# Attention stage: order and row length of the stack transfers, elu in maximum form, key copy on ScalarE

**Profile.** One profiled execution on the slowest core, in us unless ns is written; L12 is line 12 of the kernel. 1 busy time (PEld: TensorE's weight loads), 2 busy tenths in 40 slices (PEclk: granted clock), 3 DMA queues, 4 the chain that ended last, 5 costly groups with the idle time before them and its releaser, 6 DMA issues. The chain is left out here.

```text
span 3290.1 us, 61308 instructions
## 1 busy us (share of the span) xinstructions
PE 2665.8 (81%) x17584; PEld 2081.2 (63%) x17584; DVE 1547.8 (47%) x4231; ACT 1164.8 (35%) x2964; POOL 1130.0 (34%) x1180
## 2 busy tenths in 40 slices
PE   2899989999899879852555999689998647999977
PEld 1566666666666668751333878556666635999955
DVE  2466676676767510275111333376664621233333
ACT  1355544554455322220111666421121312444411
POOL 2222332233223100013775121476661156122265
PEclk9778897898889889855666999899999568999978
DMA  4664466455645243221222333211110411111123
GB/s 112 127 111 88 100 134 111 96 110 114 127 90 99 36 169 145 77 68 46 65 65 64 113 115 114 85 49 43 41 36 1 100 47 55 48 50 50 51 59 95
DMA packets 202907, 272.10 MB, mean 83 GB/s; under 512 B 38482, under 2 KB 181053, under 8 KB 197525
## 3 DMA queue, kind: packets, MB, share of 16 engines
q1 hardware_dynamic: 175062, 221.80, 28.9%
q0 software_dynamic: 27648, 47.90, 5.1%
HBM read 161.66 MB, written 107.84 MB: 82 GB/s over the span
## 5 line engine op out<-in xcount | busy, mean ns | idle before, releaser
L595 ACT ACTIVATE a_P<-a_S,a_nmax 108x171 f32<-108x171 f32 (+1 forms) x576 | 192.6, 389 | 110.4 <-DVE a_nmax L587 108.6
L587 DVE TENSOR_REDUCE a_nmax<-a_S 108x2 f32<-108x342 f32 (+1 forms) x288 | 132.8, 465 | 193.2 <-PE a_S L575 183.1
L2082 POOL DMA_INDIRECT h_rows<-e_ys,h_pst x192 | 196.8, 1025 | 57.3 <-issue 56.7
L1659 POOL DMA_INDIRECT e_xs<-e0s_xst,e0s_pst x192 | 189.9, 989 | 64.5 <-issue 64.5
L617 ACT COPY a_PT<-a_T 108x342 f32<-108x342 f32 (+1 forms) x288 | 119.0, 413 | 150.9 <-PE a_T L607 79.1
L401 POOL TENSOR_TENSOR a_rstd<-a_spread_v,a_half 108x6 f32<-108x6 f32 x16 | 21.4, 1336 | 431.3 <-DVE a_spread_v L395 431.3
L1874 POOL COPY e1x_w2b<-e_w 128x576 f32 x88 | 73.0, 830 | 280.7 <-PE e1x_y L1904 268.6
L446 PE MATMUL a_A<-a_xnT,a_w_qk 96*96 96x324 f32 x512 | 163.2, 465 | 6.2 <-DVE a_q2T L535 4.2
L572 PE MATMUL a_S<-a_window,a_identb 108*108 108x342 bf16 (+1 forms) x288 | 113.2, 394 | 47.3 <-issue 19.3
L1874 POOL COPY e0x_w2b<-e_w 128x192 f32 x177 | 61.8, 349 | 246.5 <-PE e0x_y L1904 245.2
L1897 DVE TENSOR_TENSOR e1x_hid<-e1x_gate,e1x_silu 128x384 f32<-128x384 f32 x88 | 49.1, 558 | 203.2 <-PE e1x_gate L1884 203.2
(11 more groups left out here) (385 smaller groups left out, 6795.4 us busy)
## 6 DMA issues: line engine op xcount, KB each, us to landing
a_stack<-a_parts_dram SPq DMA_DIRECT2D x384, 121.5 KB, 7.9
a_xin<-x SPq DMA_DIRECT2D x32, 1176.0 KB
a_parts_dram<-a_parts SPq DMA_DIRECT2D x64, 364.5 KB, 3.8
e_xs<-m_zeros SPq DMA_DIRECT2D x16, 1062.0 KB, 5.3
e0x_xb<-e_xs SPq DMA_DIRECT2D x177, 96.0 KB, 1.9
e_ys<-e0x_yo SPq DMA_DIRECT2D x177, 96.0 KB, 1.6
e_xs<-m_zeros SPq DMA_DIRECT2D x16, 528.0 KB, 5.9
e1x_xb<-e_xs SPq DMA_DIRECT2D x88, 96.0 KB, 1.9
```

Of the source, the lines that this page charges most:

```text
L587: dve.tensor_reduce(nmax[:, u % 3, :], Sb[u % 2][0:TC, 0:2 * w].rearrange("p (e k) -> p e k", e=2), AX.X, ALU.max, negate=True).then_inc(n ...
L595: ins = act.activation(P[u % 3][:, e, KW - w:KW], Sb[u % 2][0:TC, e * w:(e + 1) * w], ACT.Exp, bias=nmax[:, u % 3, e:e + 1])
L1659: pool.indirect_dma_start(out=mx.xs, out_offset=bass.IndirectOffsetOnAxis(ap=pst[p][:, c, k:k + 1], axis=0), in_=xst[p][:, c, :], in_offse ...
L2082: pool.indirect_dma_start(out=rows[:, c, k, :], out_offset=None, in_=mx.ys, in_offset=bass.IndirectOffsetOnAxis(ap=pst[:, c, k:k + 1], axi ...
```

**Timings so far.**

| | before |
|---|---|
| time, median of 3 (lowest to highest) | 3278.05 us (3276.49 to 3284.83) |
| the profiled execution: time / span | 3291.88 us / 3290.1 us |
| attention stage (0 to 1133 us): PE busy | 983.77 us |
| attention stage: DVE / ACT / POOL busy | 744.85 / 528.57 / 322.70 us |
| attention stage: granted TensorE clock | 0.86 of full speed |
| rest of the span (2157 us): PE busy, clock | 1682.08 us, 0.85 |
| stack transfers: count, size, median time from issue to landing | 384, 121.5 KB, 7.9 us |

**Reference program.**

```python
qkv = (xn @ attn_qkv_w + attn_qkv_b).reshape(B, L, 3, H, E)
scores = jnp.einsum('bhqe,bhke->bhqk', q, k) * scale
attn = softmax(where(mask, -10000.0, scores)); ao = einsum('bhqk,bhke->bhqe', attn, v)
q2, k2, v2 = jnp.split(xn @ ssm_qkv_w + ssm_qkv_b, 3, axis=-1)
q2 = elu(q2) + (1.0 + 0.0001);  k2 = elu(k2) + (1.0 + 0.0001)
kv_cumsum = cumsum(einsum('blhe,blhf->blhef', k2, v2), axis=1);  k_cumsum = cumsum(k2, axis=1)
so = einsum('blhe,blhef->blhf', q2 * scale, kv_cumsum) / (einsum('blhe,blhe->blh', q2 * scale, k_cumsum) + 0.0001)
```

**Modification.** Four things change together.

- SyncE issues the stacks 0 and 1 of b + 1 ahead of image load 1 of b + 2. VectorE begins to read image load 1 one slot later.
- On the host the 96 columns of each half of the query and key weights are reordered, so that a partition number is (element, head) and not (head, element). The source of a stack piece is then one contiguous run of 6 x 648 bf16 (7,776 bytes) per partition, where it was six of 648 (1,296 bytes). Pieces whose parts follow one another go in one transfer: a key stack takes 3 transfers in place of 6.
- elu in maximum form: elu(y) + 1.0001 is computed as max(y + 1.0001, min(exp(y), 1) + 0.0001), a tensor_scalar in SBUF and then one operation on PSUM, where it was max(y + 0.0001, 0.0001) from PSUM and then an addition in SBUF.
- The bias copy of the key from PSUM goes from VectorE to ScalarE (slot 13 both times).

```diff
+    RUNS_Q, RUNS_K = (1, 1, 1, 1, 1, 1), (3, 2, 1)
-        def k_dve(dve, b):
+        def k_act(act, b):
-                a_done(dve.tensor_scalar(kT[:, k, :], Ab[j % 2][0:HD, 0:L], vec(KB)[:, k:k + 1], None, ALU.add), j)
+                a_done(act.activation(kT[:, k, :], Ab[j % 2][0:HD, 0:L], ACT.Identity, bias=vec(KB)[:, k:k + 1]), j)
...
-                for n, part in enumerate(STACK_K if t % 2 else STACK_Q):
-                    sp.dma_start(stack[t][n * HE:(n + 1) * HE, :, :, :].rearrange("p g k l -> p g (k l)"),
-                                 parts_dram[t][part].rearrange("(g p) l -> p g l", p=HE)).then_inc(stack_in[t], 16)
+                at = 0
+                for n in RUNS_K if t % 2 else RUNS_Q:
+                    part = (STACK_K if t % 2 else STACK_Q)[at]
+                    sp.dma_start(stack[t][at * HE:(at + n) * HE, :, :, :].rearrange("p g k l -> p (g k l)"),
+                                 parts_dram[t][part:part + n].rearrange("n (p g) l -> (n p) (g l)", p=HE)).then_inc(stack_in[t], 16)
+                    at += n
...
+                dve.tensor_scalar(elu_e[:, k, :], elu_e[:, k, :], 1.0, 1e-4, ALU.min, ALU.add).then_inc(elu_low, 1)
-                a_done(dve.tensor_scalar(dst[:, k, :], Ab[j % 2][0:HD, 0:L], vec(QB2E + n)[:, k:k + 1], 1e-4,
-                                         ALU.add, ALU.max), j)
-                dve.wait_ge(A_free[j % 2], (AJ // 2) * b + j // 2 + 1)
-                dve.scalar_tensor_tensor(out=dst[:, k, :], in0=elu_e[:, k, :], scalar=1.0, in1=dst[:, k, :],
-                                         op0=ALU.min, op1=ALU.add).then_inc(elu_dve, 1)
+                dve.wait_ge(elu_low, 4 * b + 2 * n + k + 1)
+                a_done(dve.scalar_tensor_tensor(out=dst[:, k, :], in0=Ab[j % 2][0:HD, 0:L], scalar=vec(QB2E + n)[:, k:k + 1],
+                                                in1=elu_e[:, k, :], op0=ALU.add, op1=ALU.max), j)
...
-                for t, at in ((0, BEFORE - SLOTS + 14), (1, BEFORE)):
+                for t, at in ((0, BEFORE - SLOTS + 14), (1, BEFORE + 1)):
...
+            if has(b + 1):
+                stack_parts(sp, b + 1, (0, 1))
             if has(b + 2):
                 load_x(sp, b + 2, 1)
-            if has(b + 1):
-                stack_parts(sp, b + 1, (0, 1))
...
+    def heads_inner(w):
+        qk = w[..., 0:2 * D].reshape(w.shape[:-1] + (4, NH // 2, HE))
+        return np.concatenate([np.swapaxes(qk, -1, -2).reshape(w.shape[:-1] + (2 * D,)), w[..., 2 * D:]], -1)
```

More of the change, by code:

```diff
@@ L97, in shape_constants @@
     c["c_window"] = mask.reshape(TC, -1)
-    c["c_headblock"] = np.kron(np.eye(NH // 2, dtype=f), np.ones((HE, VW), f))
+    c["c_headblock"] = np.tile(np.kron(np.eye(NH // 2, dtype=f), np.ones((1, VW), f)), (HE, 1))
     c["c_causal"] = (i[:, None] <= i[None, :]).astype(f)
@@ L246, in attention_stage @@
         O_free = sem("O_free")
-        elu_act, elu_dve = sem("elu_act"), sem("elu_dve")
+        elu_act, elu_low = sem("elu_act"), sem("elu_low")
         first_ok, residue_ok = sem("first_ok"), sem("residue_ok")
@@ L464, in q_act @@
                                       bias=vec(QB)[:, k:k + 1], scale=HE ** -0.5), j)
-        def k_dve(dve, b):
-            need(dve, residue_ok, 4 * (b - 1) + 2)
+        def k_act(act, b):
+            need(act, residue_ok, 4 * (b - 1) + 2)
             for k in range(2):
                 j = 5 + k
-                dve.wait_ge(A_full, AJ * b + j + 1)
-                a_done(dve.tensor_scalar(kT[:, k, :], Ab[j % 2][0:HD, 0:L], vec(KB)[:, k:k + 1], None, ALU.add), j)
+                act.wait_ge(A_full, AJ * b + j + 1)
+                a_done(act.activation(kT[:, k, :], Ab[j % 2][0:HD, 0:L], ACT.Identity, bias=vec(KB)[:, k:k + 1]), j)
         def whole(p, t):
@@ L482, in first_part @@
             else:
-                act.wait_ge(elu_dve, 4 * b + 2 * (t - 1))
+                act.wait_ge(A_free[1], (AJ // 2) * b + 2 + t)
+                act.wait_ge(A_free[0], (AJ // 2) * b + 3 + t)
             need(act, parts_out[(t + 2) % 4], 16 * (b + t // 2))
@@ L510, in stack_parts @@
                 sp.wait_ge(parts_out[t], 16 * b + 16)
-                for n, part in enumerate(STACK_K if t % 2 else STACK_Q):
-                    sp.dma_start(stack[t][n * HE:(n + 1) * HE, :, :, :].rearrange("p g k l -> p g (k l)"),
-                                 parts_dram[t][part].rearrange("(g p) l -> p g l", p=HE)).then_inc(stack_in[t], 16)
-        def elu_exp(act, b, n):
-            need(act, elu_dve, 4 * b + 2 * n)
+                at = 0
[4 more added lines that the diff above has]
+                    at += n
+        def elu_exp(act, b, n):
+            if n == 0:
+                need(act, A_free[0], (AJ // 2) * (b - 1) + 6)
+                need(act, A_free[1], (AJ // 2) * (b - 1) + 5)
+            else:
+                act.wait_ge(A_free[1], (AJ // 2) * b + 4)
+                act.wait_ge(A_free[0], (AJ // 2) * b + 5)
             for k in range(2):
@@ L568, in scores @@
                 for t in range(2):
-                    pe.wait_ge(stack_in[t], 16 * len(STACK_Q) * (b + 1))
+                    pe.wait_ge(stack_in[t], 16 * len(RUNS_K if t % 2 else RUNS_Q) * (b + 1))
             out, w = s_bank(pe, b, u), width(c)
@@ L674, in transpose_k2 @@
         def transpose_k2(pe, b, p):
-            pe.wait_ge(elu_dve, 4 * b + 4)
+            pe.wait_ge(A_free[1], (AJ // 2) * b + 5)
+            pe.wait_ge(A_free[0], (AJ // 2) * b + 6)
             out = s_bank(pe, b, U)
@@ L989, in side @@
                     tokens_xhat(dve, q)
-                if n == BEFORE + 13:
-                    k_dve(dve, q)
                 if n == BEFORE + 18:
@@ L1035, in side @@
                     q_act(act, q)
+                if n == BEFORE + 13:
+                    k_act(act, q)
                 if n == BEFORE + 18:
@@ L1134, in _ @@
                 dve.tensor_scalar(vec(QB), vec(QB), HE ** -0.5, None, ALU.mult).then_inc(consts_ok, 1)
-                dve.tensor_scalar(vec(QB2E), vec(QB2), 1e-4, None, ALU.add).then_inc(consts_ok, 1)
-                dve.tensor_scalar(vec(KB2E), vec(KB2), 1e-4, None, ALU.add).then_inc(consts_ok, 1)
+                dve.tensor_scalar(vec(QB2E), vec(QB2), 1.0 + 1e-4, None, ALU.add).then_inc(consts_ok, 1)
+                dve.tensor_scalar(vec(KB2E), vec(KB2), 1.0 + 1e-4, None, ALU.add).then_inc(consts_ok, 1)
                 dve.tensor_tensor(vec(SB_), vec(SB_), vec(PB), ALU.add).then_inc(consts_ok, 1)
@@ L2709, in by_rows @@
         return w.reshape(w.shape[0], w.shape[1] // p, p, w.shape[2]).transpose(2, 0, 1, 3)
+    def heads_inner(w):
+        qk = w[..., 0:2 * D].reshape(w.shape[:-1] + (4, NH // 2, HE))
+        return np.concatenate([np.swapaxes(qk, -1, -2).reshape(w.shape[:-1] + (2 * D,)), w[..., 2 * D:]], -1)
+    for n in ("attn_qkv_w", "attn_qkv_b", "ssm_qkv_w", "ssm_qkv_b"):
+        a["L0_attn_" + n] = heads_inner(a["L0_attn_" + n])
     for n in ("attn_in_proj_w", "attn_out_proj_w", "attn_mlp_w1", "attn_mlp_w2", "attn_mlp_w3", "ffn_w_router", "ffn_sg",
```

**Estimate beforehand.** TensorE was taken to set the attention stage's pace at 65.05 us per image; 3.6 us of stop plus 3 us of slow clock, 6.6 us for about 15 images, some 100 us, gave 3178 us, range 3135 to 3235 us.

**Outcome.** Change in run time: -0.66%.

The changed kernel takes 3262.33 us (median of 11 runs, 3239.26 to 3273.78), the kernel before 3278.05 us (median of 11 runs, 3272.43 to 3291.03). The ratio is 0.9934 with a 95% interval from 0.9914 to 0.9954: faster by 15.7 us at the medians and by some 22 us by the ratio, where about 100 us were forecast. The profiled execution of the changed kernel took 3247.45 us (span 3245.7 us), that of the kernel before 3291.88 us.

A forecast was written before the change was run, and what follows sets the result against it.

The forecast's parts named there:

- the right sign: Whole kernel: faster by over 0.3% with a chance of 0.92, within 0.3% 0.05, slower 0.03.
- 6.6 us for each image: Attention stage: 3.6 us of TensorE waiting plus 3 us of slow clock saved per image, some 100 us over about 15.
- the stop: Attention stage, where one image ends: TensorE stands about 3.6 us before the first score of the next image.
- I read the stop as the wait for stacks.: Before an image's first score: TensorE waits 3.6 us for stacks 0 and 1, issued behind an image load of about 1.2 MB.
- the stacks would land some 11 us ahead: Issued first, stacks 0 and 1 land near 616 us, some 11 us before the image's last matmul.
- It costs twice: At an image's end: TensorE's wait also lowers the clock to 0.64 over 19 us; 3 us of that come back.
- the slow stretch: Around an image's end: 19 us at granted clock 0.64, between stretches at 1.00, holding TensorE's wait and what follows.
- nothing on the path: Attention stage: elu keeps two VectorE operations, key copy moves 1.1 us per image to a waiting ScalarE; within 5 us.
- The other stages stay.: Stages outside attention: their times do not change.
- The rival: Image load 1 comes late, VectorE waits, the wait moves to slot 1: about 3290 us; only slower overall given, 0.03.

**Why the prediction was wrong.**

The prediction had the right sign. It forecast 3178 us, a gain of about 100 us; measured were 3262.33 us, 15.7 us less than before at the medians and some 22 us by the ratio of 0.9934, whose interval allows 15 to 28 us. The gain that it added up, 6.6 us for each image, does not exist: the stop that it was to take away is the turn of a loop, and it stayed. What was gained came from elsewhere.

**What made the kernel faster.** Some 10 us come from the first expert stage, which the diff does not touch: 305.7 and 304.8 us before, 295.0 and 295.7 us after, with TensorE's work unchanged and its wait for block loads down from 19.0 to 9.6 us. With the transfers alone changed the whole kernel gained 0.29% (interval 0.04 to 0.54%) and its trace shows this stage at 294.7 us and an attention stage no shorter than before. SyncE issues these loads. At the turn of its loop its next instruction comes 217 or 218 ns after the branch in every kernel whose SyncE program is as before (seven traces) and 119 ns after it in the others (four traces), among them the one that only writes out the attention loop. And of TensorE's waits, 18.2 of the 19.0 us before and 7.9 of the 9.6 us after are for the load that SyncE issues first behind such a turn. So it is not the stacks' earlier landing that helps. That it is the place to which SyncE's later code has moved is argued, not shown; the two gaps that shrank, by 98 and 85 ns on 42 turns, are some 8 of the 10 us, and no run isolates them.

Some 5 us more come from the attention stage: TensorE's idle time fell from 99.1 and 95.5 us to 91.9 and 93.4 us. The rest may be the granted clock: its mean is 0.854 in eleven executions of the changed kernel and 0.853 in 52 of the kernel before, and by the 2.3 us for each 0.001 that the executions of the kernel before show, that is an estimate of some 3 to 4 us. The two halves, each measured alone, add up to the whole: the elu form with the key copy 0.9966, the transfers 0.9971.

**"I read the stop as the wait for stacks."** This step failed, and it carried the largest term, 3.6 us for each of about 15 images. The stop stands before every second image, five in all (19.3 us together), and is the turn of a loop that holds two images: with the loop written out and nothing else changed it was gone, with the stacks as late as ever. With the stacks early it stayed, 3.5 to 3.9 us long. That the stacks would land some 11 us ahead was right: ahead of the stop at 607.28 us they landed at 592.38 us, and TensorE finished the old image at 603.42 us. It gained nothing, since the trace of the kernel before has them landed at 624.89 us, 2.8 us before TensorE finished the old image there. A row that names no releaser was given one by what stood near. The Trainium skill, Runtime: NRT & Kernel Launch, section "Instruction fetch mechanics", says that a taken branch to code that is not at hand stalls until it has been fetched; the traces agree, with 3.4 to 4.4 us at the turns (two traces of each of the two kernels), two to four transfers on the instruction queue q14 in each, and no such stop where there is no turn. Which engine's code they bring the trace does not say.

**"It costs twice", 3 us of clock for each image.** This step, that the stop also sets off the slow stretch behind it, failed as well. The clock falls at the end of images without a stop too (1.00, then 0.59, then 1.00 in the kernel before). With the loop written out, so that all stops were away, the clock was lower, not higher: 0.82 for 0.87 and 0.89 over the same matmuls, 0.839 for 0.853 in the mean of all executions, and the ratio 1.0012.

**The elu form and the key copy "nothing on the path".** Wrong in small. With both inputs in SBUF, VectorE's addition lasted up to 3.1 us beside GpSimd; the new form reads PSUM and took 0.55 us every time (550 to 552 ns). TensorE's wait of 0.81 us for a mask went with it. Part of that came back in each image: its wait for another result of VectorE, the state, grew from 0.61 to 0.89 us, and the key copy on ScalarE brought a new wait of about 0.25 us for a tile that ScalarE copies (a_PT). With elu and the key copy together, transfers as before, the ratio was 0.9966; with elu alone 1.0039, with the key copy alone 1.0092. In both of these it is mostly TensorE's busy time that rose for the same matmuls: from 972.7 and 966.9 us to 987.8 and 981.6 us with elu alone, and to 990.1 us with the key copy alone; the mean granted clock is 0.842 and 0.846, for 0.853 before and 0.855 with both. Why the clock is granted less to either alone stays open. The Trainium skill, SBUF — State Buffer, section "Who interferes with whom", states that a VectorE instruction with two SBUF inputs contends with a GpSimd instruction that reads SBUF; the traces agree, since the addition took 491 to 494 ns whenever GpSimd was idle and moving one GpSimd addition away cut the longest from 3106 to 1743 ns. The first operation of the new form, in SBUF with one input, is not free of it: 308 to 327 ns while GpSimd was idle, up to 1473 ns beside it.

**"The other stages stay."** Failed: the first expert stage, 10 us shorter, holds the largest part of the gain.

**The rival,** that image load 1 comes late and moves the stop to slot 1, did not happen: in the changed kernel no wait for it stands among TensorE's or VectorE's waits between images 1 and 14.

**What to carry to other kernels.**

Before a stop is put down to a transfer, add the transfer's issue time to its longest landing time and see whether it had landed; and look whether the stop comes once per unit of work or once per turn of the loop. Where the clock rises and falls within the work, split each stage into the engine's busy and idle time for the same instructions and compare the mean granted clock of all executions: what is idle is the schedule's, and a wait that is taken away can come back as slower matmuls. And compare the stages that the change does not touch: code that moves can change them.

**What the runs showed of the hardware that was not expected.**

- The turn of the large loop stops TensorE for 3.4 to 4.4 us in the four traces of the two kernels, and to take all five away gained nothing (ratio 1.0012): the granted clock over the same 5062 matmuls fell to 0.82 from 0.87 and 0.89, and over the whole span to 0.839 from 0.853 in the mean of all executions.
- One and the same short loop on SyncE turns in 217 to 218 or in 119 ns, and one register move in it is followed after 116 or 31 ns, in kernels that differ only in code elsewhere in the program; with it went 10 us of a stage of 305 us.
- A VectorE addition of 324 elements per partition with both inputs in SBUF took 0.49 us alone and 3.1 us while GpSimd ran two operations of 1.4 us back to back; in a form with one input in PSUM it took 0.55 us in all 64 cases, 46 of them beside GpSimd.
- Two traces of one program differ by 14 us (kernel before) and 21 us (elu alone, on two chips) of TensorE's busy time over the same ten images, while the idle time agrees to about 1 us.
